# Layer-norm epsilon as a third statistics triple, edge sums shared with GpSimd, and new order tables in a four-block transformer kernel

## The chip, the cores and the metric

The kernel runs on one core of one Trainium2 chip. The metric is the time of one execution on the device in microseconds, lower is better. Engines are named as in the profile: PE is TensorE (matmuls; PEld its weight loads), DVE is VectorE, ACT is ScalarE, POOL is GpSimd, SP is SyncE, which issues most DMAs.

## The reference, cut to what matters

`x` is 128 sequences of 32 rows of 128 features; `cond_1024` has a condition vector for each sequence; the mask has 11 integers for each pair of rows. All is float32. Four layers follow one another, here with their shapes only where the change touches them:

```python
# layer 0: graph attention, two directions d, 16 heads, keys are the first 20 rows
self_feat = concat(x, cond_or_zero) @ W_self.T + b_self
for d in (0, 1):
    A = adj (transposed over rows for d == 1)[:, :, :20, :]
    vb = A @ w_bias + b_bias                      # labels of an edge, 11 weights
    aff = where(A.sum(-1) > 0, q.k / sqrt(8), -9e15) + vb
    output += softmax(aff) @ values ...
x = x + relu(output)
# layers 1, 2, 3: x = x + gate * f(norm(x) * scale + shift), twice in each
norm(x) = (x - mean) * rsqrt(var + EPS)           # EPS 1e-5, 1e-5, 1e-6, 1e-6, 1e-5, 1e-5
# f is causal attention (layer 1), attention (layer 3), or an MLP with Gelu
```

So there are four attentions (a0 and a1 of the graph, a2 causal, a3 plain) and six "blocks" j = 0 to 5, each with one layer norm.

## The kernel before, in words

The 4096 rows are cut into 8 chunks of 512 rows (16 sequences). Chunk c lives in stream c % 4: four streams have buffers and two PSUM banks each, so chunks 0 to 3 run side by side and chunks 4 to 7 follow them in the same buffers. A chunk is a fixed list of stages (`list_stages`, `chunk_stages`). Each engine runs one flat sequence of stages: the table `MERGE` has a string of digits for each engine, and each digit says which stream (4 is the setup) gives its next stage. `ORDERS` is made from it. Each engine issues in that order, and waits on semaphores for what other engines deliver. The tables are written out by hand in the sense that no code in the file makes them.

The parts that the change touches:

- *Layer norm.* DVE runs `stats` (bn_stats per tile of 128 rows, four in a chunk, L941), `aggr` (bn_aggr to mean and variance, L946) and `mean`: two small reductions, one negates the mean (L949), one adds the epsilon that lies beside the variance in the tile `mv` (L950). POOL then runs `rstd`, a power of -0.5 (L665), and `nmr`, the product with the negated mean (L668). ACT applies both (`norm`, L776), PE transposes (L1111), DVE multiplies by the scale (`modulate`, L958), POOL adds the shift (`modulate`, L675), and PE's next matmuls read that. POOL also adds base rows (`base`, L651).
- *Edges.* The grid of 32 x 4 x 11 integers of each row is loaded by DMA into a tile that shares memory with the expanded keys (`keys_gate`). POOL casts it to float (`edges` 0, L614). DVE counts each edge's labels (L876). POOL turns counts into 0 or -9e15 (L618) and multiplies the grid by the label weights (`edges` 1, L620). DVE sums again (L876), joins both with the bias (`join`, L879) and transposes for the second direction (`across`, L883). The edges of chunk c + 4 are worked out during block 5 of chunk c, after its `nmr` and before its `modulate`. The expanded keys of a0 (`expand`, POOL L638 and ACT L744) wait for the join, since they overwrite the grid.
- *Graph scores.* PE writes scores of a pair of head groups to two PSUM banks (L1072), two sequences of 8 heads by 20 keys side by side at a step of 160. DVE adds the edges in two instructions, one for each bank (`edged`, L898), then takes the maximum (`top`, L906), POOL subtracts it (`lower`, L657), ACT takes the exponential (`exp`, L767).
- *ACT evacuations of a2* (queries L731, keys L738, expand L748, gather L771) use the form Identity with a bias column that holds zeros. ACT loads a function table where exponential and Gelu alternate (at L767 and L781).
- *PE.* The `values` stages (L1099, 64 matmuls with 64 weight loads) and `scores` stages (L1072, L1079) consist of many small instructions; the others of a few large ones.

Of the kernel before, what the change touches and what calls it, by code (L numbers as in the profile page):

```python
# [14 lines left out]
P = 128  # L15
# [33 lines left out]
EPS = [1e-5, 1e-5, 1e-6, 1e-6, 1e-5, 1e-5]  # L49

# [50 lines left out]
def list_stages():  # L101
# [4 lines left out]
    for j, (kind, _, hidden, _) in enumerate(BLOCKS):  # L106
        stages += [("stats", j), ("aggr", j), ("mean", j), ("rstd", j), ("nmr", j), ("norm", j), ("modulate", j)]
# [16 lines left out]
EDGES = [("edges", 0), ("edges", 1), ("join", 0), ("across", 0)]  # L124
# [3 lines left out]
def chunk_stages(c):  # L128
# [8 lines left out]
    else:  # L137
# [7 lines left out]
    "vector": ("rowsum", "edges", "join", "across", "edged", "top", "lowered", "turn", "recip", "divide", "self_out", "graph_out",  # L145
               "stats", "aggr", "mean", "gated", "added", "modulate"),
    "scalar": ("self", "queries", "keys", "expand", "vals", "exp", "gather", "norm", "hidden"),
    "gpsimd": ("edges", "expand", "lower", "graph_sum", "rstd", "nmr", "modulate", "base"),
# [14 lines left out]
def order(engine, merge):  # L163
# [5 lines left out]
    "tensor": ("011020102410401040021412040020420233102223130202123232110212310100303113023023202320310113213031"  # L169
               "000002210020323331132120123022022122311113101321300120032133331031200222233301011201123223203012"  # L170
               "110012321333322132033310103010021223022222003230123032211010111131012121101323313012323323322323"
               "332102101322311000133130123302120312232001313131120201202001313301312032220223012011221130310300"
               "300000121312332333303302102222113032030022101131123230331002001102311233002302031032002101223013"
               "213223000212013113133133133311"),
    "vector": ("010100211200044001010142421004210024020232231020030202302022022031212130133112113321102021220100"
               "231031310103323103020300323203132231332321113222020210001123301111313300102020322233023333131111"
               "003020012222021111122223231300332001013111022313030232320203002012130233233222103200110121122233"
               "111113313232030230111133333311133323200221101012123332212020222223323213122020121313011021303100"
               "131021213131023201033003020323101232313131212302012120001211013130031300000323033223232333002301"
               "010111222220332103033002022223101121133333100003011111202331332320022030002200112020000232231013"  # L180
               "211331133311111333331320203311"),
    "scalar": ("444444014010001441102000440042222402103211222243311133220310000133333020222210113310122000103213"
               "333201322022131110123002313303123220001021103022223121101231332013231333000122022331230211010213"
               "022011113133321222221003333312121010003333323112220203213121110102000133033123022221033110103010"
               "023233303120221302300123211220331000021231110032303301231002321223010311133133"),
    "gpsimd": ("010210100202131020232403220010311300232212211321301003330132230022003111002202013311320012201221"
               "103221332103211311333000320332223200313221111113332303102213120322132302231122010311310210013003"
               "30322321121100300223323320011220022131300223032110331130203110001323133001220232113313130"),
    "sync": ("002102240113021333210230201102313002321203110212332011320313221312230033011201302302103130232012"
               "310132031"),  # L190
# [1006 lines left out]
```

## Time and profile before

| what | value |
|---|---|
| median of 3 runs (lowest, highest) | 591.34 us (586.5, 595.13) |
| the profiled execution, its own time | 593.51 us |
| its span, first to last instruction | 591.4 us |
| mean granted clock of PE | 0.899 |
| busy: PE, DVE, ACT, POOL | 86%, 77%, 63%, 57% |

All rows below come from that one profiled execution. An engine's busy time excludes waits and the issue of DMAs. "idle before, releaser" says how long the engine stood before such instructions and what ended it; "issue" there means that nothing visible ended it. The chain that ended last is followed back from the last instruction. The granted clock is in parts of full speed.

### The profile page before, as it was taken

What the parts mean: (1) busy time and instruction counts of PE and PEld (TensorE: products, weight loads), DVE (VectorE), ACT (ScalarE), POOL (GpSimd) and SP (SyncE); (2) the same over time, 40 slices, a digit from 0 to 9 for tenths busy, and PEclk for the clock granted to TensorE, in tenths of its full rate; (3) what the DMA queues carried; (4) which work ended last, traced back from release to release, by engine and by line L of the source; (5) the groups of instructions that cost most, each with busy time, mean ns of one, the idle gap of its engine ahead of it and who ended that gap; (6) DMA issues with size and microseconds to landing.
All of it is one profiled execution on the core that took longest, in us unless ns stands there. A gap on an engine that the chain in (4) does not pass through costs nothing.

```text
span 591.4 us, 21380 instructions
## 1 busy us (share of the span) xinstructions
PE 507.3 (86%) x9126; PEld 365.4 (62%) x9126; DVE 455.2 (77%) x1149; ACT 371.4 (63%) x622; POOL 339.6 (57%) x375
## 2 busy tenths in 40 slices
PE   4997798888889998569999995976879999887997
PEld 1565565664668676345857764654657876655685
DVE  6668777897787878769876884689997688889862
ACT  5865824556678879546658772435567578784852
POOL 4957755462374777549538744446644489763332
PEclk9989857697899999977999996597999999988799
DMA  8712231432024433614414123016123244351221
GB/s 292 294 30 62 61 108 27 108 79 58 31 66 109 117 101 104 177 42 120 123 57 97 37 60 93 2 45 164 24 72 79 74 107 124 93 113 48 69 73 71
DMA packets 40397, 53.38 MB, mean 90 GB/s; under 512 B 5872, under 2 KB 31216, under 8 KB 40304
## 3 DMA queue, kind: packets, MB, share of 16 engines
q1 hardware_dynamic: 39840, 51.14, 30.5%
q8 instruction: 72, 1.18, 0.9%
q10 hardware_dynamic: 432, 0.88, 0.4%
q0 software_dynamic: 32, 0.01, 0.3%
q14 instruction: 21, 0.17, 0.1%
HBM read 39.68 MB, written 2.88 MB: 72 GB/s over the span
## 4 chain that ended last, share of the span: by engine, by line
PE 62%; DVE 13%; POOL 9%; issue 8%; ACT 5%; DMA 2%; SPq 1%; DVEq 0%; POOLq 0%
PE work L1135 13%; PE work L1145 11%; PE work L1072 7%; PE work L1099 6%; PE work L1079 5%; PE work L1034 4%; PE work L1043 4%; POOL keys_gate L638 3%; PE work L1111 3%; PE work L1038 3%; DVE mx L906 2%; DMA keys_gate<-in_adj 2%; POOL xm L675 2%; PE work L1122 2%; ACT xn L776 2%
## 5 line engine op out<-in xcount | busy, mean ns | idle before, releaser
L1135 PE MATMUL work<-xm,w_layer 128*128 128x256 f32 (+1 forms) x240 | 93.2, 519 | 2.1 <-POOL xm L675 1.6
L776 ACT ACTIVATE xn<-x,nmr,rstd 128x128 f32<-128x128 f32 x192 | 78.4, 483 | 25.9 <-POOL nmr L668 25.9
L1145 PEld LDWEIGHTS work<-w_layer,prob 128*128 128x128 f32 x704 | 85.6, 196 | 13.1 <-ACT prob L781 6.7
L1145 PE MATMUL work<-w_layer,prob 128*128 128x128 f32 x704 | 89.4, 280 | 0.8 <-ACT prob L781 0.8
L781 ACT ACTIVATE prob<-work,first 128x512 f32<-128x512 f32 x88 | 59.2, 685 | 49.1 <-PE work L1135 48.5
L665 POOL TENSOR_TENSOR rstd<-veps,neg_half 128x4 f32<-128x4 f32 x48 | 48.8, 1017 | 69.3 <-DVE veps L950 69.2
L675 POOL TENSOR_TENSOR xm<-turned_in,mod 128x256 f32<-128x256 f32 x96 | 57.0, 615 | 54.1 <-DVE turned_in L958 53.7
L767 ACT ACTIVATE prob<-prob 128x640 f32<-128x640 f32 (+1 forms) x64 | 55.7, 892 | 40.3 <-POOL prob L657 34.5
L915 DVE STREAM_TRANSPOSE prob<-prob 128x1024 f32<-128x1024 f32 x64 | 77.6, 1225 | 2.3 <-ACT prob L767 2.3
L1099 PEld LDWEIGHTS work<-vbd,prob 128*32 128x32 f32 x4096 | 47.3, 120 | 39.8 <-issue 29.4
L1099 PE MATMUL work<-vbd,prob 128*32 128x36 f32 x4096 | 54.1, 211 | 20.1 <-issue 14.3
L651 POOL TENSOR_TENSOR x<-x,keys_gate 128x512 f32<-128x512 f32 x48 | 60.7, 1273 | 1.7 <-DMA keys_gate<-gates 1.7
L657 POOL TENSOR_TENSOR prob<-prob,mx 128x640 f32<-128x640 f32 x32 | 40.6, 1271 | 35.6 <-DVE mx L906 35.6
L1135 PEld LDWEIGHTS work<-xm,w_layer 128*128 128x128 f32 x240 | 43.7, 203 | 23.4 <-issue 11.5
L1072 PE MATMUL work<-keys_gate,qT 64*32 64x160 f32 x1024 | 49.8, 353 | 4.3 <-issue 1.3
L1079 PE MATMUL work<-keys_gate,qT 32*32 32x128 f32 x2048 | 41.1, 288 | 13.0 <-issue 7.3
L906 DVE TENSOR_REDUCE mx<-work 128x32 f32<-128x1024 f32 x32 | 38.9, 1216 | 16.5 <-PE work L1079 16.4
L965 DVE TENSOR_TENSOR work<-work,keys_gate 128x512 f32<-128x512 f32 x48 | 33.0, 691 | 23.4 <-PE work L1145 17.0
L958 DVE TENSOR_TENSOR turned_in<-work,mod 128x256 f32<-128x256 f32 x96 | 35.8, 414 | 18.4 <-PE work L1111 18.2
L1111 PE MATMUL work<-ident,xn 128*128 128x128 f32 x192 | 39.7, 314 | 11.3 <-ACT xn L776 10.2
L638 POOL TENSOR_TENSOR keys_gate<-turned_in,head_mask 128x1024 f32<-128x1024 f32 x16 | 30.3, 1893 | 30.4 <-ACT turned_in L738 30.4
L898 DVE TENSOR_TENSOR prob<-work,edge 128x320 f32<-128x320 f32 x64 | 28.2, 481 | 25.1 <-PE work L1072 25.1
(134 smaller groups left out, 965.2 us busy)
## 6 DMA issues: line engine op xcount, KB each, us to landing
keys_gate<-gates SPq DMA_DIRECT2D x192, 128.0 KB, 3.3
vbd<-v_ev SPq DMA_DIRECT2D x128, 72.0 KB, 2.5
keys_gate<-in_adj SPq DMA_DIRECT2D x8, 704.0 KB, 5.9
turned_in<-in_x_tok SPq DMA_DIRECT2D x8, 256.0 KB, 3.0
out_x<-x SPq DMA_DIRECT2D x8, 256.0 KB, 2.0
turned_in<-in_x_feat SPq DMA_DIRECT2D x7, 256.0 KB, 4.4
w_layer<-in_weights SPq DMA_DIRECT2D x2, 768.0 KB, 13.1
prob<-in_modw SPq DMA_DIRECT2D x1, 768.0 KB, 11.0
```

The lines of the kernel that those rows point to most:

```text
L651: pool.tensor_tensor(x[s][:], x[s][:], gate[s][:, :, 1], ALU.add).then_inc(based[s], 1)
L675: pool.tensor_tensor(turned_out[:, ts], as_seqs(xm0[s][:])[:, ts], shift[:, ts].unsqueeze(3).broadcast_to([P, T // 2, BT, S]), ALU.add).th ...
L767: act.activation(e, e, ACT.Exp).then_inc(exped[s], 1)
L776: act.activation(xn[s][:, t], x[s][:, t], ACT.Identity, scale=rstd[s][:, t:t + 1], bias=nmr[s][:, t:t + 1]).then_inc(xn_ready[s], 1)
L781: act.activation(hT[s][u], bank(s, f"h{j}.{u}"), GELU[BLOCKS[j][3]], bias=vec(HID_BIAS[j], u)).then_inc(h_ready[s], 1)
L915: dve.transpose(e, e).then_inc(turned[s], 1)
L1072: last = pe.matmul(to, qT[s][rows, q * S:(q + 1) * S], kbd_graph[s][rows, :, q * n:(q + 1) * n], start=True, stop=True)
L1079: last = pe.matmul(to[:, b * GH * n:(b + 1) * GH * n], qT[s][rows_g, q * S:(q + 1) * S], kbd[s][rows_g, :, q * n:(q + 1) * n], start=(a != ...
L1099: last = pe.matmul(out_h[S * b:S * b + S, :, head], weight, vbd[s][:, :, b * H + (PG * pair + i) * GH + h], start=True, stop=True)
L1111: last = pe.transpose(bank(s, f"xn{a}")[:, t * P:(t + 1) * P], xn[s][:, t], ident[:])
L1135: last = pe.matmul(bank(s, f"h{j}.{u}")[:, at], w[UP[j]][:, 0, u * D:(u + 1) * D], xm[s][:, at], start=True, stop=True)
L1145: last = pe.matmul(bank(s, f"y{j}")[:, t * D:(t + 1) * D], hT[s][u][:, t * P:(t + 1) * P], w[DOWN[j]][:, u], start=(u == 0 and t == 0), st ...
```

## The change

Epsilon: the statistics tile gets nine numbers a row tile, the six of bn_stats and a third triple (0, 0, 128 times epsilon), set once; bn_aggr over nine gives mean and variance with epsilon, the `mean` stage goes, and POOL negates the mean ahead of the power. Edges: DVE counts on the integer grid as it was loaded (`absent`); POOL casts, multiplies and tests in one stage (`labels`); DVE sums (`summed`); POOL joins (`join`, two instructions). Scores: PE writes at a step of 256, and DVE adds the edges of a pair in one instruction. Attention a2: ACT copies without a bias column. The order tables of all five engines are new.

```diff
-EDGES = [("edges", 0), ("edges", 1), ("join", 0), ("across", 0)]
+EDGES = [("absent", 0), ("labels", 0), ("summed", 0), ("join", 0), ("across", 0)]
...
-    "tensor": ("011020102410401040021412040020420233102223130202123232110212310100303113023023202320310113213031"
...
+    "tensor": ("010410210401420102404101420002022031221023120233023322311312010021300110323220032032013231113031"
...
-        stats = per_stream(sb, "stats", [P, T, 6])
-        mv = {eps: per_stream(sb, f"mv{n}", [P, T, 3]) for n, eps in enumerate(sorted(set(EPS)))}
-        veps = per_stream(sb, "veps", [P, T])
+        stats_all = sb("stats_all", [P, len(EPS_KINDS), NS, T, 9])
+        stats = {eps: [stats_all[:, n, s] for s in range(NS)] for n, eps in enumerate(EPS_KINDS)}
+        mv = per_stream(sb, "mv", [P, T, 2])
...
+            pool.memset(stats_all[:].rearrange("p e s t k -> p (e s t) k")[:, :, 6:8], 0.0)
+            for n, eps in enumerate(EPS_KINDS):
+                pool.memset(stats_all[:, n].rearrange("p s t k -> p (s t) k")[:, :, 8], D * eps)
...
+                if kind == "labels":
+                    pool.wait_ge(count_ready[s], count(c, 1, 1))
+                    grid = adj_f[s].rearrange("p (q l) -> p q l", l=L)
+                    pool.tensor_copy(adj_f[s], adj_f[s].bitcast(I32)).then_inc(adj_ready[s], 1)
+                    pool.wait_ge(adj_ready[s], count(c, 2, 1))
+                    pool.tensor_tensor(grid, grid, wb.unsqueeze(1).broadcast_to([P, BT * S, L]), ALU.mult
+                                       ).then_inc(adj_ready[s], 1)
+                    pool.tensor_scalar(missing, missing, 0.0, -NEG, ALU.is_le, ALU.mult)
+                if kind == "join":
+                    pool.wait_ge(dve_step[s], count(c, OWN_STEPS, OWN["summed", 0]))
+                    pool.tensor_scalar(labelled, labelled, bb, 1.0, ALU.add, ALU.mult).then_inc(label_ready[s], 1)
+                    pool.wait_ge(label_ready[s], count(c, 1, 1))
+                    pool.tensor_tensor(missing, missing, labelled, ALU.add).then_inc(edge_ready[s], 1)
...
                 if kind == "rstd":
-                    pool.wait_ge(veps_ready[s], count(c, NBLK, a + 1))
-                    pool.tensor_tensor(rstd[s][:], veps[s][:], neg_half[:], ALU.pow).then_inc(rstd_ready[s], 1)
+                    pool.wait_ge(dve_step[s], count(c, OWN_STEPS, OWN["aggr", a]))
+                    pool.tensor_tensor(neg_mean[s][:], mv[s][:, :, 0], neg_one[:], ALU.mult).then_inc(rstd_ready[s], 1)
+                    pool.tensor_tensor(rstd[s][:], mv[s][:, :, 1], neg_half[:], ALU.pow).then_inc(rstd_ready[s], 1)
...
+                    if a == 2:
+                        act.activation(qT[s][:], bank(s, f"q a{a}"), ACT.Copy, scale=SCALE).then_inc(q_ready[s], 1)
...
+                if kind == "absent":
+                    dve.wait_ge(adj_loaded[s], count(c, 16, 16))
+                    dve.tensor_reduce(flat[:, 0], grid.bitcast(I32), AX_X, ALU.add).then_inc(count_ready[s], 1)
+                if kind == "summed":
+                    chain(adj_ready, 2, 2)
+                    dve.tensor_reduce(flat[:, 1], grid, AX_X, ALU.add).then_inc(dve_step[s], 1)
...
-                    for g in range(PG):
-                        edges = edge[s][:, att, g * half:(g + 1) * half, 0:n].unsqueeze(2)
-                        dve.tensor_tensor(dst[:, g].rearrange("p (b h) m -> p b h m", b=half),
...
+                    raw = work[s][:].rearrange("p g (b q) -> p (g b) q", b=BT // PG)[:, :, 0:GRAPH_HEADS * n]
+                    edges = edge[s][:, att, :, 0:n].unsqueeze(2)
...
-                        dve.bn_aggr(mv[EPS[a]][s][:, t, 0:2], stats[s][:, t]).then_inc(dve_step[s], 1)
-                if kind == "mean":
-                    own("aggr", a)
-                    dve.tensor_reduce(neg_mean[s][:], mv[EPS[a]][s][:, :, 0:1], AX_X, ALU.add, negate=True)
-                    dve.tensor_reduce(veps[s][:], mv[EPS[a]][s][:, :, 1:3], AX_X, ALU.add).then_inc(veps_ready[s], 1)
+                        dve.bn_aggr(mv[s][:, t], stats[EPS[a]][s][:, t]).then_inc(dve_step[s], 1)
...
-                            to = work[s][S * t:S * t + S, b // half, b % half * wide:(b % half + 1) * wide]
+                            to = work[s][S * t:S * t + S, b // half, b % half * C // 2:b % half * C // 2 + wide]
```

## Rows read from the trace of the kernel before

**Rows 1.** The page, busy us, share of the span and instructions.

```profile
PE 507.3 (86%) x9126; PEld 365.4 (62%) x9126; DVE 455.2 (77%) x1149; ACT 371.4 (63%) x622; POOL 339.6 (57%) x375
```

**Rows 2.** The page, the chain that ended last, by engine.

```profile
PE 62%; DVE 13%; POOL 9%; issue 8%; ACT 5%; DMA 2%; SPq 1%; DVEq 0%; POOLq 0%
```

**Rows 3.** Five of 40 equal windows: length, busy us (instructions), granted clock, DMA.

```profile
core 0: us, PE busy (x) PEld busy (x) DVE busy (x) ACT busy (x) POOL busy (x), PEclk, DMA share, GB/s
...
14.80:29.60 14.80, 13.53 (x80) 7.89 (x79) 9.77 (x12) 12.85 (x23) 13.64 (x9) 0.96 0.76 293
...
118.30:133.10 14.80, 13.27 (x358) 9.84 (x358) 13.88 (x43) 8.69 (x15) 9.57 (x11) 1.00 0.32 79
...
266.10:280.90 14.80, 14.34 (x226) 8.62 (x227) 13.94 (x20) 9.76 (x17) 13.57 (x13) 0.72 0.42 121
...
487.90:502.70 14.80, 13.66 (x78) 9.81 (x78) 12.66 (x65) 12.80 (x25) 13.79 (x20) 1.00 0.48 124
...
532.30:547.00 14.70, 11.04 (x316) 8.28 (x302) 13.51 (x38) 6.46 (x12) 5.14 (x5) 0.90 0.15 47
```

**Rows 4.** The chain in order of time: start us, us, what.

```profile
80.86 0.07 DVE neg_mean L949
...
131.58 1.02 POOL rstd L665
...
545.83 0.16 DVE neg_mean L949
...
545.99 0.07 DVE veps L950
```

**Rows 5.** Groups by line and form on POOL: busy us, mean ns, idle before.

```profile
L675 POOL TENSOR_TENSOR xm<-turned_in,mod 128x256 f32<-128x256 f32 x96 | 57.0, 615 | 54.1 <-DVE turned_in L958 53.7
...
L620 POOL TENSOR_TENSOR keys_gate<-keys_gate,edge_w 128x1408 f32<-128x1408 f32 x8 | 23.7, 2957 | 0.5
...
L614 POOL CAST keys_gate<-keys_gate 128x1408 f32<-128x1408 int32 x8 | 10.9, 1357 | 5.2 <-DMA edge_w<-in_edge_w 4.1 <-DMA keys_gate<-in_adj 1.1
...
L668 POOL TENSOR_TENSOR nmr<-neg_mean,rstd 128x4 f32<-128x4 f32 x48 | 9.6, 200 | 3.5
...
L618 POOL TENSOR_SCALAR edge<-edge 128x128 f32<-128x128 f32 x8 | 5.2, 649 | 14.7 <-DVE edge L876 14.4
```

**Rows 6.** The same view, on DVE.

```profile
L876 DVE TENSOR_REDUCE edge<-keys_gate 128x128 f32<-128x1408 f32 x16 | 25.6, 1604 | 8.0 <-POOL keys_gate L620 4.9 <-POOL keys_gate L614 3.0
L906 DVE TENSOR_REDUCE mx<-prob 128x32 f32<-128x640 f32 x32 | 25.5, 803 | 0.3
...
L946 DVE BATCH_NORM_AGGREGATE mv<-stats 128x2 f32<-128x6 f32 x192 | 18.0, 156 | 1.2
...
L879 DVE SCALAR_TENSOR_TENSOR edge<-edge,edge_w 128x128 f32<-128x128 f32 x8 | 5.4, 670 | 0.1
```

**Rows 7.** DVE in order of time: start us, us, instruction.

```profile
28.58 0.84 DVE L898 TENSOR_TENSOR prob<-work,edge 128x320 f32<-128x320 f32 x2
...
270.53 0.34 DVE L879 SCALAR_TENSOR_TENSOR edge<-edge,edge_w 128x128 f32<-128x128 f32 x1
...
278.79 1.22 DVE L879 SCALAR_TENSOR_TENSOR edge<-edge,edge_w 128x128 f32<-128x128 f32 x1
```

**Rows 8.** The same view, on POOL.

```profile
24.44 2.31 POOL L638 TENSOR_TENSOR keys_gate<-turned_in,graph_mask 128x1280 f32<-128x1280 f32 x1
...
278.59 2.54 POOL L651 TENSOR_TENSOR x<-x,keys_gate 128x512 f32<-128x512 f32 x2
```

**Rows 9.** Groups by line and form, on ACT.

```profile
L781 ACT ACT_TABLE_LOAD x18 | 23.1, 1283 | 0.3
...
L731 ACT ACTIVATE qT<-work,qb_col 128x512 f32<-128x512 f32 x32 | 21.7, 686 | 38.6 <-PE work L1034 38.6
...
L759 ACT ACTIVATE v_ev<-work 128x512 f32<-128x512 f32 x16 | 9.5, 595 | 4.1 <-PE work L1043 3.9
```

**Rows 10.** Who waited for whom on PE: total us, times, longest.

```profile
PE work L1099 <- issue: 14.3, 8, 2.7
```

**Rows 11.** PE in order of time, with the idle time before.

```profile
251.89 0.64 PE L1079 MATMUL work<-keys_gate,qT 32*32 32x128 f32 x6 [5.16 <-issue]
```

## What the change should do to the time, predicted before it ran

> **What bounds the kernel now.** I read four views, from the whole to the part. The page's busy line first: TensorE is the fullest engine, with VectorE behind it and ScalarE and GpSimd well under two thirds [rows 1]. The chain that ended last says the same with more force: TensorE carries 62% of it, VectorE 13%, GpSimd 9%, ScalarE 5%, and 8% is "issue", time in which nothing that the profile shows was awaited [rows 2]. The span in 40 equal windows then tells where the other engines take over: VectorE is busy 13.0 us or more of 14.8 in eight windows, from 118.30 to 532.30, and GpSimd in three, from 14.80 to 487.90 [rows 3]. In 266.10 to 280.90, where the first four chunks hand over to the last four, both are full at once, and the clock granted to TensorE is 0.72, a mix of its two levels, 2.4 and 1.2 GHz [rows 3]. So this is a TensorE kernel with stretches in which VectorE or GpSimd decides, and a microsecond taken off VectorE is worth a microsecond only in about a fifth of the span (8 of 40).
>
> **Part 1: the two "mean" reductions go, a negation on GpSimd comes.** 48 pairs (6 blocks by 8 chunks) of small VectorE reductions go. On the chain ten such pairs stand, from 80.86 to 545.99; a whole pair takes 0.16 + 0.07 = 0.23 us [rows 4], and the ten come to 2.0 us. So 48 x 0.23 = 11.0 us of VectorE go, 2.0 of them on the chain. In their place GpSimd does one more 128x4 product ahead of the power; the nearest row is the nmr product, 0.200 us [rows 5]. 48 of them are 9.6 us of GpSimd. The power is on the chain at six places (one is 131.58 [rows 4]), so 6 x 0.2 = 1.2 come back. Chain: -2.0 + 1.2 = -0.8; bounds -2.0 (GpSimd overlaps it) and +1.0 (it queues ahead of other work as well). The aggregate reads nine numbers where it read six, 0.156 us each, 192 times [rows 6]; by the slope between reductions of 640 and 1408 elements, (1.604 - 0.803) / 768, about 1 ns an element [rows 6], that is 0.6 us in all, in proportion to the numbers read it would be 15 us. I take the first, since an instruction of six numbers at 156 ns is nearly all fixed cost.
>
> **Part 2: one edge sum for a pair.** 64 additions of 320 elements become 32 of 640. Two of them together take 0.84 us [rows 7]; the nearest single VectorE row of 640 elements takes 0.803 [rows 6]. 32 x 0.04 = 1.3 us of VectorE; bounds 0 and, if the second fixed cost is gone wholly, 5.
>
> **Part 3: edges.** VectorE loses the join, eight of 0.670 us, 5.4 us [rows 6]; the two reductions of 1.604 stay, the first now on int32 data (bounds: the same, or 1.36 us longer, the time of GpSimd's cast of that grid [rows 5], which would be 8 x 1.36 = 11 us; I take the same, since both read four bytes an element). GpSimd gets the join as a scalar step of 0.649 and a 128x128 sum, which no row has; between 0.200 for 4 elements and 0.615 for 256 it comes to 0.40 [rows 5]. So 8 x 1.05 = 8.4 us. The join on VectorE took 0.34 us at 270.53 and 1.22 at 278.79, the latter from the start of a GpSimd sum at 278.59 to just after its first half ended [rows 7, 8]. The Trainium skill, "SBUF — State Buffer", "Who interferes with whom", says that a VectorE instruction with two SBUF inputs is fully blocked by a GpSimd instruction that reads SBUF and started first. By that rule, which these two rows bear out, the join was dear on VectorE because of GpSimd, and moving it takes the whole 5.4 away. The same skill's "GPSIMD Engine Reference", "Engine selection", speaks against the move: a two-input elementwise step is about twice as slow on GpSimd; by it the join would cost 8 x 2 x 0.34 = 5.4 us there, under the 8.4 above.
>
> **VectorE's sum.** 11.0 + 1.3 + 5.4 = 17.7 us go. 2.0 of it is counted on the chain; the other 15.7 count in a fifth of the span: -3.1. Bounds 0 (hidden everywhere behind TensorE) and -15.7. **GpSimd's sum.** 9.6 + 8.4 = 18.0 come; 1.2 is counted, 16.8 x 3/40 = +1.3. Bounds 0 and +16.8.
>
> **Part 4: the handover waits.** The cast, which ran on GpSimd as soon as the grid had landed, now follows VectorE's first reduction, and cast, product and test make one block of 1.36 + 2.96 + 0.65 = 4.97 us [rows 5]. Behind it stands the join, which waits at the head of GpSimd's queue for VectorE's second sum, 1.6 us. In the new GpSimd table nothing lies between block and join for chunks 5 and 7, one modulation (two of 0.615) for chunk 6, three small stages and a modulation for chunk 4. So GpSimd stands about 1.6 + 1.6 + 0.4 = 3.6 us there, with base sums and modulations behind it, and TensorE's next matmuls wait on modulations. Against it, the path per stream is no longer: before, power 1.0, nmr 0.2, cast 1.36, reduction 1.6, test and product 3.6, second sum 1.6, join 0.67; after, the reduction runs beside power and nmr, then 4.97, 1.6, 1.05. I take half, +1.8; bounds 0 and +16 (third rival). At the start, chunk 0's expand began at 24.44 [rows 8] behind three casts, two tests and two products, 11.3 us; now it stands behind two blocks and a join, 11.0, but the first block begins one reduction later: 11.0 + 1.6 - 11.3 = 1.3, of which half is late for TensorE, +0.7; bounds -0.3 and +1.6.
>
> **Part 5: ScalarE.** 24 plain evacuations of attention 2 become copies without a pointer: 0.686 to 0.595 at best [rows 9], -2.2 us. Counting the changes between exponential and Gelu in the two ScalarE tables gives 30 table loads before and 32 after; each is 1.283 us [rows 9], +2.6. Together +0.4 on an engine with 5% of the chain: 0.
>
> **Part 6: the new orders.** TensorE waited for "issue" in nine long spells, eight on the value matmuls (14.3 us) and one of 5.16 at 251.89 on score matmuls [rows 10, 11], 19.5 us. All stand inside or behind stages of many small matmuls (a value stage is 128 TensorE instructions, a score stage 64 to 144). In the old table I count runs of such stages with nothing between: six reach 400 instructions, up to 640; in the new one two do, up to 544. What runs hold above 256 instructions falls from 1664 to 1088, by 35%. 35% of 19.5 is 6.8; I take -5, as some of the nine stand in shorter runs that remain. Bounds -13 (two thirds) and +6 (new places take over the stalls). Less standing also lets the granted clock stay up: -1.5, an estimate, about a third of what 266.10 to 280.90 lost, 14.34 x 0.28 = 4.0 [rows 3]; bounds -6 and +4. The Trainium skill, "Runtime: NRT & Kernel Launch", "Instruction fetch mechanics", has instructions refilled in blocks of 256 while the engine runs, with the crossing mostly hidden; by that rule the order of stages would give nothing here, and the sum would be 6.5 us higher. The waits of up to 5.16 us show that it isn't hidden everywhere in this program.
>
> **The sum.** -0.8 - 3.1 + 1.3 + 1.8 + 0.7 + 0 - 5 - 1.5 = -6.6 us, about. The profiled execution took 593.51 us (span 591.4), so 586.9; it lies 2.2 above the median of the runs, 591.34. Carried to the median: **584.7, say 585**.
>
> **Rivals.** *The orders do more.* Half of the issue waits go (-10) and VectorE's relief counts by half (-8): with the rest (-0.8 + 1.3 + 1.8 + 0.7 - 1.5) -16.5, 575. For it: four long runs fewer, and VectorE full in the windows where TensorE is not; against it: the longest wait followed an interleaved place, with values, a norm, values and scores. *Nothing comes back.* The freed VectorE time lies beside TensorE's, and the issue waits only move: -0.8 + 1.3 + 1.8 + 0.7 - 3.1 is 0, so 591. For it: TensorE's 62% of the chain. *GpSimd decides at the handover.* If GpSimd reaches each block late, each of the four handovers pays the cast (1.36), the wait at the join (1.6) and the join (1.05), 4.0 us, 16 in all, and the clock falls after it (+4); with half the gains (-5) 606. For it: 266.10 to 280.90, GpSimd already full; against it: the path per stream is no longer. It decides from the point where the modulations behind a join hold up TensorE's matmuls for longer than they do now.
>
> **Chances.** The forecast 0.47 (its own range 578 to 591), orders 0.23, nothing 0.18, GpSimd 0.12. A change of 2% (11.8 us: 579.5 or 603.2) is about what can be told from none. Faster by more: the orders' case and the forecast's lower edge, 0.26; slower: most of GpSimd's, 0.10; within, 0.64. The range runs from 570, under the orders' case, to 602, into GpSimd's.
>
> **What would show it.** Right: no mean rows, and the power starts within 0.3 us of the last aggregate; VectorE near 437 us busy, GpSimd near 358; edge sums near 0.80; the join's wait on GpSimd near 4 us; 32 table loads; TensorE's issue waits near 14 us. Wrong: issue waits as before or in new places, GpSimd idle behind VectorE's second edge sum by over 8 us, aggregates at 0.2 us or more, a mean granted clock that moved by over 0.03 either way.

## The result, and the profile after

The changed kernel takes 569.32 us (median of 4 runs, 564.56 to 571.46); the kernel before took 592.14 in the 4 runs beside it. The ratio is 0.961, with an interval of 0.952 to 0.971: it is faster, by 22.8 us where the forecast had 6.6, and just under the range. Here and below, ratios and their intervals compare the fast executions alone (those within 1.5% of a kernel's fastest one) and are left out where only one was fast, while microseconds are medians of all executions.

The profiled execution took 564.56 us with a span of 562.8 at a granted clock of 0.924, against 591.4 at 0.899. First the page's busy line and its chain by engine:

```profile
PE 493.3 (88%) x9126; PEld 358.4 (64%) x9126; DVE 439.4 (78%) x1013; ACT 367.2 (65%) x624; POOL 352.6 (63%) x435
...
PE 63%; DVE 12%; POOL 9%; ACT 8%; issue 6%; DMA 1%; ACTq 0%; DVEq 0%; POOLq 0%
```

Beside [rows 1]: TensorE executes the same 9126 matmuls, so its work is unchanged, yet it was busy for 14.0 us less (507.3 to 493.3), which with the same instructions goes with the higher clock, and it stood idle for 14.6 us less (591.4 - 507.3 = 84.1 before, 562.8 - 493.3 = 69.5 after). Those two are the 28.6 us by which the spans of these two executions differ. VectorE lost 15.8 us and GpSimd gained 13.0. In the chain [rows 2] "issue" gives way most (8 to 6%), VectorE, DMA and SP's queue by a point each; ScalarE takes 3 points more and TensorE one.

The groups by line, engine and form that answer to [rows 5, 6 and 9]:

```profile
L669 POOL TENSOR_TENSOR neg_mean<-mv,neg_one 128x4 f32<-128x4 f32 x48 | 9.6, 200 | 70.2 <-DVE mv L961 69.9
...
L913 DVE TENSOR_TENSOR prob<-work,edge 128x640 f32<-128x640 f32 x32 | 25.9, 815 | 22.6 <-PE work L1083 22.4
L961 DVE BATCH_NORM_AGGREGATE mv<-stats_all 128x2 f32<-128x9 f32 x192 | 19.1, 162 | 1.5
...
L893 DVE TENSOR_REDUCE edge<-keys_gate 128x128 f32<-128x1408 int32 x8 | 12.8, 1600 | 0.0
L896 DVE TENSOR_REDUCE edge<-keys_gate 128x128 f32<-128x1408 f32 x8 | 12.8, 1600 | 5.1 <-POOL keys_gate L618 5.0
...
L737 ACT ACTIVATE qT<-work 128x512 f32<-128x512 f32 x8 | 4.8, 596 | 20.4 <-PE work L1045 20.4
...
L625 POOL TENSOR_TENSOR edge<-edge 128x128 f32<-128x128 f32 x8 | 3.6, 454 | 0.7
L623 POOL TENSOR_SCALAR edge<-edge,edge_w 128x128 f32<-128x128 f32 x8 | 3.0, 372 | 4.4 <-DVE edge L896 4.3
```

No operation is a surprise. The edge sum of a pair takes 0.815 us, the aggregate of nine numbers 162 ns where one of six took 156, and the reduction of integers as long as that of floats (1600 ns both). The join on GpSimd is 0.372 + 0.454 = 0.83 us.

The waits of TensorE and of GpSimd (engine, line, what was waited for: us in all, times, longest):

```profile
PE work L1110 <- issue: 10.0, 7, 2.7
...
PE work L1090 <- issue: 1.7, 1, 1.7
```

```profile
POOL keys_gate L616 <- DVE edge L893: 12.6, 4, 8.3
...
POOL edge L623 <- DVE edge L896: 4.3, 3, 1.7
```

The issue waits came to 11.9 us; the long ones [rows 10, 11] had been 19.5, and all of them 22.9. The wait at the join is 4.3 us in all over eight chunks, not at each of them. With the 12.6 us ahead of the cast, GpSimd stood 16.9 us for VectorE's edge sums; the kernel before stood 14.4 us for them, at its test (L618 in [rows 5]).

### The profile page after: what moved, and what is told of

It is laid out like the page before. It is cut to its first block, busy times and chain, and to the rows that moved or that the text cites. A ratio compares the mean times of both kernels' runs of the same rounds, so it can differ in the third digit from the quotient of the medians.

```text
span 562.8 us, 21306 instructions
## 1 busy us (share of the span) xinstructions
PE 493.3 (88%) x9126; PEld 358.4 (64%) x9126; DVE 439.4 (78%) x1013; ACT 367.2 (65%) x624; POOL 352.6 (63%) x435
## 4 chain that ended last, share of the span: by engine, by line
PE 63%; DVE 12%; POOL 9%; ACT 8%; issue 6%; DMA 1%; ACTq 0%; DVEq 0%; POOLq 0%
PE work L1146 12%; PE work L1156 11%; PE work L1083 7%; PE work L1110 6%; PE work L1045 5%; PE work L1090 4%; PE work L1122 4%; PE work L1049 3%; PE work L1054 3%; DVE prob L930 3%; ACT xn L793 3%; POOL xm L680 2%; POOL keys_gate L618 2%; PE work L1133 2%; DVE mx L921 2%
## 5 line engine op out<-in xcount | busy, mean ns | idle before, releaser
L1146 PE MATMUL work<-xm,w_layer 128*128 128x256 f32 (+1 forms) x240 | 87.8, 495 | 2.7 <-POOL xm L680 2.7
L1146 PEld LDWEIGHTS work<-xm,w_layer 128*128 128x128 f32 x240 | 41.4, 193 | 24.2 <-issue 15.4
L669 POOL TENSOR_TENSOR neg_mean<-mv,neg_one 128x4 f32<-128x4 f32 x48 | 9.6, 200 | 70.2 <-DVE mv L961 69.9
L1083 PE MATMUL work<-keys_gate,qT 64*32 64x160 f32 x1024 | 44.6, 328 | 7.2 <-ACT v_ev L771 4.7
L670 POOL TENSOR_TENSOR rstd<-mv,neg_half 128x4 f32<-128x4 f32 x48 | 48.8, 1017 | 0.0
L1083 PEld LDWEIGHTS work<-keys_gate,qT 64*32 64x32 f32 x1024 | 32.8, 117 | 17.8 <-issue 7.4
```

Source lines behind the costliest of these rows:

```text
L1083: last = pe.matmul(to, qT[s][rows, q * S:(q + 1) * S], kbd_graph[s][rows, :, q * n:(q + 1) * n], start=True, stop=True)
L1146: last = pe.matmul(bank(s, f"h{j}.{u}")[:, at], w[UP[j]][:, 0, u * D:(u + 1) * D], xm[s][:, at], start=True, stop=True)
```

## The experiments

None of these kernels leaves out any of the computation. The kernel before was run in every batch; over the 102 of its executions in them the mean is 588.8 us. Each batch has its own runs of it, and ratios are against those.

### The operations in the old order

**All new operations in the old tables.** Each new stage stands where the stage that it replaces stood; the join, now on GpSimd, follows its `labels` at once.

```diff
-    "gpsimd": ("010011002021210224032330201203301103222102211123030100313332...
+    "gpsimd": ("001101002202110202332403220010311300232212211321301003330132...
```

> All new operations (statistics triple, shared edge sums, one edge addition for a pair, copies in attention 2), with the order tables of before; only where a stage is new does it get a place (labels where the second edge stage stood on GpSimd, the join right behind it). Theory O (the orders carry the gain): 585 to 594 us, ratio 0.985 to 1.005, issue waits of TensorE 18 to 25 us as before. Theory D (VectorE's 16 us of relief carry it): 568 to 578, ratio 0.96 to 0.98.

Measured: 609.52 us against 588.39, ratio 1.044 (1.003 to 1.085). All that the change does to instructions makes this kernel slower as long as the order is the old one, by 21 us in the medians, which neither theory had; the interval leaves open by how much.

**The parts one at a time**, each put alone into the kernel before.

```diff
-        stages += [("stats", j), ("aggr", j), ("mean", j), ("rstd", j), ...
+        stages += [("stats", j), ("aggr", j), ("rstd", j), ...
```

> Only the layer norm of the change (nine statistics, no mean reductions, the negation on GpSimd) in the kernel before, with its order tables. Theory O: 588 to 592 us, ratio 0.995 to 1.0. Theory D: 578 to 584, ratio 0.978 to 0.988, VectorE 10 us less busy.

Measured, the layer norm alone: 588.24, ratio 1.004 (0.989 to 1.020). It gains nothing.

```diff
-    steps = {"edged": PG, "top": 1, "recip": 1, "stats": T, "aggr": T}
+    steps = {"edged": 1, "top": 1, "recip": 1, "stats": T, "aggr": T}
```

> The kernel before with the single edge addition for a pair (score step 256) alone, in its own order tables. If the single addition is what made the operations without the edges slower: 592 to 597 us, 1 to 2% above the kernel before. If not: within 3 us of it.

Measured, the single addition for a pair with its step of 256: 594.74 against 587.91, ratio 1.007 (1.002 to 1.013).

```diff
-                    act.activation(qT[s][:], bank(s, f"q a{a}"), ACT.Identity, scale=SCALE, bias=qb_col[:, a:a + 1]
+                        act.activation(qT[s][:], bank(s, f"q a{a}"), ACT.Copy, scale=SCALE).then_inc(q_ready[s], 1)
```

> The kernel before with the copies of attention 2 alone (no bias column), in its own order tables. If the copies are what made the operations without the edges slower: 592 to 597 us. If not: within 3 us of the kernel before, ScalarE 2 us less busy.

Measured, the copies of attention 2 alone: median 594.76, 576.14 to 596.69 in 6 runs, no ratio. Inconclusive.

```diff
-EDGES = [("edges", 0), ("edges", 1), ("join", 0), ("across", 0)]
+EDGES = [("absent", 0), ("labels", 0), ("summed", 0), ("join", 0), ("across", 0)]
```

> Only the edge stages of the change (count on the integer grid, labels and join on GpSimd) in the kernel before, with its order tables. Theory O and theory D: 588 to 594 us, ratio 0.995 to 1.005. My third rival (GpSimd decides at the handover): 598 to 606, as the join then stands at the head of GpSimd's queue for all four chunks of the handover.

Measured, the edge stages alone: 604.24 against 588.39, ratio 1.043 (1.007 to 1.078). These 15.9 us are three quarters of the loss of all operations together.

```diff
     steps = {"edged": 1, "top": 1, "recip": 1, "stats": T, "aggr": T}
-        if kind in steps or kind == "summed":
+        if kind in steps or (kind, a) == ("edges", 1):
```

> The kernel before, its order tables and its edge stages, with the new layer norm, the single edge addition and the copies of attention 2. If the old tables hide VectorE's freed 12 us wholly, as the layer norm alone showed: 585 to 590 us, within 3 us of the kernel before. If the single addition is worth something there: 580 to 585.

Measured, all but the edges in the old tables: 594.99 against 585.50, ratio 1.016 (1.007 to 1.025). So operations that take 11.3 us off VectorE (455.2 to 443.9 busy in this run) bring no gain there. That they cost something is not shown: in the two profiles, whose clocks are close (0.899 and 0.905), the first output store is issued at 296.3 us before and at 296.0 here, and from there to the end both take as long (295.1 and 295.6 us). With the edges alone the first store comes at 304.9 us, with all operations at 305.3, and the rest takes 294.4 and 293.8. So in the profiles the whole loss, some 9 us, comes with the edges and lies before the first store.

**Where the edges lose it.** GpSimd in the kernel with the edges alone, at the handover, in order of time (start us, us, instruction, idle before it and what ended that):

```profile
260.56 1.36 POOL L614 CAST keys_gate<-keys_gate 128x1408 f32<-128x1408 int32 x1 [8.35 <-DVE edge L878]
262.00 2.95 POOL L616 TENSOR_TENSOR keys_gate<-keys_gate,edge_w 128x1408 f32<-128x1408 f32 x1
265.05 0.66 POOL L618 TENSOR_SCALAR edge<-edge 128x128 f32<-128x128 f32 x1
268.20 0.37 POOL L621 TENSOR_SCALAR edge<-edge,edge_w 128x128 f32<-128x128 f32 x1 [2.50 <-DVE edge L881]
268.66 0.45 POOL L623 TENSOR_TENSOR edge<-edge 128x128 f32<-128x128 f32 x1
269.07 1.04 POOL L667 TENSOR_TENSOR rstd<-veps,neg_half 128x4 f32<-128x4 f32 x1
270.18 0.20 POOL L670 TENSOR_TENSOR nmr<-neg_mean,rstd 128x4 f32<-128x4 f32 x1
```

and TensorE of the same execution:

```profile
270.96 4.02 PE L1112 MATMUL work<-ident,xn 128*128 128x128 f32 x12 [9.27 <-ACT xn L778]
```

GpSimd stands 8.35 us for VectorE's count with the cast behind it, which before ran as soon as the grid had landed; then 2.50 us for VectorE's sum. Two powers stand behind the join, ScalarE's norms wait for them, and TensorE stands 9.27 us for those norms. The same place in the kernel before, GpSimd and then TensorE:

```profile
260.90 0.65 POOL L618 TENSOR_SCALAR edge<-edge 128x128 f32<-128x128 f32 x1 [8.30 <-DVE edge L876]
```

```profile
266.41 4.02 PE L1111 MATMUL work<-ident,xn 128*128 128x128 f32 x12 [4.40 <-ACT xn L776]
```

So the long wait for the count was there already. What the edges add is what now stands behind it: the cast (1.36), the wait for the sum (2.50) and the join (0.8), and TensorE's wait for the norms grows by 4.9 us. That is the third rival's mechanism, near its price for one handover (4.0); its 16 us for four is more than the 9 that the profiles show before the first store.

**The join later in GpSimd's queue**, in the old tables, so that norms pass it.

```diff
-    "gpsimd": ("001101002202110202332403220010311300232212211321301003330132...
+    "gpsimd": ("010011002022110202323403220010311300232212211321301003330132...
```

> The kernel before with the new edge stages alone, as in the run of the edges alone, but with GpSimd's join a place or more later in its queue (after one other stage for six chunks, four for one, none for chunk 5), as the new table has it. If the 16 us that the edges alone cost are GpSimd standing at the join: 588 to 594 us, join's wait under 8 us (it was 15.6). If they come from the block of 5 us that must follow VectorE's first count: 598 to 606, the wait for the count near 23 us as before.

Measured: 607.95 against 588.70, ratio 1.036 (1.019 to 1.053): no help. Its waits on GpSimd, after those of the edges alone:

```profile
POOL keys_gate L614 <- DVE edge L878: 23.1, 5, 10.2
POOL edge L621 <- DVE edge L881: 15.6, 8, 5.0
```

```profile
POOL keys_gate L614 <- DVE edge L878: 19.3, 5, 10.2
POOL edge L621 <- DVE edge L881: 5.0, 1, 5.0
```

The wait at the join went from 15.6 to 5.0 us, but the block in front still stands 19.3 us for the first count, as VectorE's table gives that count late (the kernel before stood 14.4 for it). In the old order it is not one stage that stands wrongly.

### The same operations in the new order

**The changed kernel again, and without one part.**

> The changed kernel itself, beside the three others of this job. Both theories: 0.955 to 0.975 of the kernel before.

Measured: 571.78 against 593.76, ratio 0.971 (0.961 to 0.981). Against the kernel with the same operations in the old tables that is some 38 us in the medians.

```diff
-        stages += [("stats", j), ("aggr", j), ("rstd", j), ...
+        stages += [("stats", j), ("aggr", j), ("mean", j), ("rstd", j), ...
```

> The changed kernel with the old layer norm (mean reductions on VectorE, put right behind each aggregate) and the bias columns in attention 2; orders, edge stages and the single edge addition as in the change. Theory O (the orders, with the freed VectorE time worth a fifth): 2 to 4 us above the changed kernel. Theory P (the orders make VectorE's time count, so that its 11 us are worth half or more under them): 5 to 9 us above it.

Measured, with the old layer norm and the bias columns: 576.09, ratio 0.984 (0.977 to 0.992), 4.3 us over the changed kernel.

```diff
-    steps = {"edged": 1, "top": 1, "recip": 1, "stats": T, "aggr": T}
+    steps = {"edged": PG, "top": 1, "recip": 1, "stats": T, "aggr": T}
```

> The changed kernel with two edge additions for a pair, the score step of 160, and the bias columns in attention 2; all else as in the change. Theory O and my sum: 0 to 2 us above the changed kernel (1.3 us of VectorE). Theory P: 1 to 3 us above it.

Measured, with two additions for a pair, the old step and the bias columns: 575.34, ratio 0.983 (0.974 to 0.991), 3.6 us over it.

> The new order tables and the new edge stages, but the old layer norm (two mean reductions on VectorE, put right behind each aggregate), the old pair of edge additions, and the bias columns in attention 2. Theory O: 570 to 578 us, ratio 0.965 to 0.98. Theory D: 583 to 593, ratio 0.985 to 1.0, as the 12 us of VectorE time that the layer norm gives back are missing.

Both edits at once, so that of the new operations only the edges are left. Measured: 576.74 against 588.39, ratio 0.990 (0.983 to 0.997). In the new order the relief of VectorE by both parts is worth 5 to 7 us in the medians (576.7 against 571.8 and 569.3); the intervals of the last two runs touch that of the changed kernel.

**Where in the tables.** All new operations; the tables are the new ones over one stretch of stages and elsewhere the old ones, with the join in its later place (the digits of TensorE's table at the cut stand for all; the other engines' tables are cut at the same place).

```diff
-               "110012321333322132033310103010021223022222003230...
+               "110102323132332103331101203100322230202213302302...
```

> All new operations; the new order tables up to the stages that TensorE's first 195 of 510 reach (before the handover), the old ones (join later) from there. If the orders gain at the handover: 590 to 600 us. If they gain everywhere alike: 580 to 588.

New up to TensorE's first 195 of 510 stages, then old: 596.68, no ratio.

> All new operations; the old order tables (join later) up to the same stages, the new ones from there. If the orders gain at the handover: 570 to 578 us. If they gain everywhere alike: 578 to 586.

Old up to there, then new: 577.25 against 588.70, ratio 0.984 (0.978 to 0.989).

> All new operations; the new order tables only for the stages between TensorE's 195th and 330th of 510, which hold the handover from the first four chunks to the last four with their edges, the old tables (join later) before and after. If the handover carries the tables' gain: 578 to 586 us, against 595 with old tables from there on and 578 with new ones from there on. If the part after it carries as much: 586 to 592.

New from stage 195 to 330 alone, the handover: 582.34 against 585.50, ratio 0.997 (0.992 to 1.002). So with the same instructions: 609.5 (old), 582.3 (new at the handover), 577.3 (new from there on), 570 (new throughout). The handover alone carries 27 of the 38 us in the medians.

**The new order behind the handover, without the edges.** The kernel with all but the edges, its tables the new ones after TensorE's first 330 stages.

```diff
-3213000212013113133133133311"),
+32022102131133133233331111"),
```

> As the run of the operations without the edges, but with the new order tables from the stages after TensorE's first 330 of 510, where the edges are long done. If the new tables are better by themselves in the last third: 5 to 9 us below the run without them. If their gain is only the edge stages' cost that they avoid: within 3 us of it.

Measured: 588.13 beside 594.99 for the old tables, ratio to the kernel before 1.000 (0.994 to 1.007). A gain of 7 us in the medians, though the two intervals just overlap. In the two profiles it lies where the tables are identical (the first store is issued at 288.62 and at 295.97 us), and the rest takes 297.9 and 295.6 us. So it is not shown that the last stretch of the tables gains by itself; what differs ahead of it is taken up under the long runs below.

**The join's place in the new order.** The changed kernel, with the join behind its block on GpSimd for all chunks.

```diff
-    "gpsimd": ("010011002021210224032330201203301103222102211123030100313332...
+    "gpsimd": ("001101002201210224033230201203301103222102211123030100313332...
```

> The changed kernel with GpSimd's join right behind its labels block for every chunk. If the join's place is what the new orders save: 578 to 586 us. If not: 568 to 574, with 2 to 4 us more of waiting at the join.

Measured: 581.95 against 588.70, ratio 0.992 (0.984 to 0.999), some 12 us over the changed kernel in the medians. Its waits, GpSimd and then TensorE:

```profile
POOL keys_gate L615 <- DVE edge L892: 13.5, 5, 8.6
POOL edge L622 <- DVE edge L895: 13.5, 8, 2.6
```

```profile
PE work L1109 <- issue: 9.3, 7, 2.8
...
PE work L1121 <- ACT xn L792: 7.5, 2, 6.5
```

One wait of 1.7 us for each of eight chunks (13.5), where the changed kernel has 4.3 in three, and TensorE stands 6.5 us for norms at one place. The first output store is issued at 300.8 us instead of 284.5; from the first to the last store both take 275.7 us (576.5 - 300.8, and 560.3 - 284.5 = 275.8). All of the loss lies before the first store, but not all of it at the handover. TensorE's 3151st matmul, still ahead of it, starts at 207.1 us instead of 198.3: 8.8 of the 16.3 us are lost by then, among the first four chunks, whose joins moved as well. The kernel with the old layer norm, whose joins were not moved, is as late there (207.5 us), so these 8.8 us are not shown to be the join's. That leaves 7.5 us at the handover. GpSimd in the changed kernel at this place:

```profile
239.84 0.20 POOL L669 TENSOR_TENSOR neg_mean<-mv,neg_one 128x4 f32<-128x4 f32 x1 [1.35 <-DVE mv L961]
239.99 1.02 POOL L670 TENSOR_TENSOR rstd<-mv,neg_half 128x4 f32<-128x4 f32 x1
...
242.35 1.36 POOL L616 CAST keys_gate<-keys_gate 128x1408 f32<-128x1408 int32 x1
243.79 2.96 POOL L618 TENSOR_TENSOR keys_gate<-keys_gate,edge_w 128x1408 f32<-128x1408 f32 x1
246.83 0.66 POOL L620 TENSOR_SCALAR edge<-edge 128x128 f32<-128x128 f32 x1
...
251.77 1.19 POOL L680 TENSOR_TENSOR xm<-turned_in,mod 128x256 f32<-128x256 f32 x2 [0.31 <-DVE turned_in L969]
252.93 0.37 POOL L623 TENSOR_SCALAR edge<-edge,edge_w 128x128 f32<-128x128 f32 x1
253.39 0.45 POOL L625 TENSOR_TENSOR edge<-edge 128x128 f32<-128x128 f32 x1
```

and VectorE:

```profile
239.47 0.29 DVE L961 BATCH_NORM_AGGREGATE mv<-stats_all 128x2 f32<-128x9 f32 x3
239.68 1.57 DVE L893 TENSOR_REDUCE edge<-keys_gate 128x128 f32<-128x1408 int32 x1
...
248.02 1.60 DVE L896 TENSOR_REDUCE edge<-keys_gate 128x128 f32<-128x1408 f32 x1
```

The count ends at 241.25, 1.1 us before GpSimd comes to the cast; in between GpSimd has a base sum and the end of a norm to do. The sum ends at 249.62, 3.3 us before GpSimd comes to the join, with a modulation and, in the rows left out, two norms between. Neither cast nor join has a wait behind its row. In the old order the same instructions had 8.35 and 2.50 us of standing before them, above.

**The same kernels at one clock.** The granted clock differs between these kernels, and over the executions of the kernel before 0.01 of it goes with 4.5 us (last section). The last column is an estimate: the mean time, carried to a clock of 0.915 by that slope. Single executions scatter by about 3 us around it, the batches of the kernel before by 1.

| kernel | median, us | mean clock | at 0.915, us |
|---|---|---|---|
| before (102 executions) | 588.5 | 0.911 | 586.8 |
| edges alone, old tables | 604.2 | 0.899 | 598.2 |
| all new operations, old tables | 609.5 | 0.892 | 597.8 |
| all but the edges, old tables | 595.0 | 0.905 | 589.7 |
| single addition alone, old tables | 594.7 | 0.900 | 588.6 |
| new order at the handover | 582.3 | 0.917 | 582.6 |
| new order from the handover on | 577.3 | 0.916 | 578.5 |
| changed, join early | 582.0 | 0.910 | 579.8 |
| changed, old layer norm | 576.1 | 0.909 | 573.2 |
| changed, two additions | 575.3 | 0.912 | 572.3 |
| changed (10 executions) | 569.9 | 0.917 | 570.7 |

At one clock the new tables are worth 27 us with the same operations, 15 of them at the handover; the new operations cost 11 us in the old tables, all of it with the edges; the join's place is worth 9, and each of the two parts in the new order 2, within the scatter. The three kernels with the new edge stages in the old order have a mean clock of 0.893 over 14 executions, where the kernel before had 0.911 over the 44 beside them. The lower clock may thus be a result of the standing. No run separates the two, so the medians and this column are two readings of the same runs.

### The long runs of small matmuls

The forecast put the worth of the new tables into TensorE's waits for issue. In the kernel before, seven stages of TensorE's table alone were moved into the six runs of 400 and more small instructions, so that no run is longer than 352.

```diff
-    "tensor": ("01102010241040104002141204002042023310222313020212323211021231...
+    "tensor": ("01102010241040104002141204002042023310222313021022323211021031...
```

> The kernel before with seven single stages of TensorE's table moved into the middle of its six runs of 400 or more small instructions, so that none holds more than 352; nothing else is changed. If the long runs cause the issue waits, as my step on the orders has it: issue waits fall from 23 us to 12 to 17, time 5 to 8 us below the kernel before. If the waits come from elsewhere (instructions that arrive late while other transfers run): issue waits 19 to 25, time within 3 us of the kernel before.

Measured: 583.39 against 593.76, ratio 0.994 (0.987 to 1.000). The waits of TensorE:

```profile
PE work L1111 <- ACT xn L776: 14.4, 7, 4.4
PE work L1099 <- issue: 8.5, 6, 2.4
...
PE work L1079 <- issue: 7.4, 3, 5.4
```

The waits for issue at the value matmuls fell from 14.3 [rows 10] to 8.5 us, and all of them from 22.9 to 16.4. But TensorE's idle time, span less busy time, fell only from 84.1 to 82.7: its wait for norms grew from 10.2 to 14.4. Nor does the count of the forecast tell the waits: what runs hold above 256 instructions is 480 here and 1088 in the changed kernel, with 16.4 and 11.9 us of issue waits. The table puts the kernels side by side, each from its profile:

| kernel | span | PE idle | of it issue | the rest |
|---|---|---|---|---|
| before | 591.4 | 84.1 | 22.9 | 61.2 |
| runs split | 585.6 | 82.7 | 16.4 | 66.3 |
| edges alone, old tables | 599.3 | 94.7 | 15.6 | 79.1 |
| all new operations, old tables | 599.0 | 94.7 | 19.7 | 75.0 |
| changed, join early | 579.0 | 83.5 | 10.7 | 72.8 |
| changed | 562.8 | 69.5 | 11.9 | 57.6 |

The kernel with the early join has fewer issue waits than the changed one and is 16 us longer in span; that with the edges alone has a third fewer than before and is longer. From the old tables to the new ones, with the same operations, TensorE's idle time falls by 25.2 us, 7.8 of it issue; most is waiting for other engines. From the kernel before to the changed one it falls by 14.6, and 11.0 of that is issue.

**The longest of these waits.** The split did not remove the wait of 5.16 us at the handover [rows 11]; there it is

```profile
251.19 0.64 PE L1079 MATMUL work<-keys_gate,qT 32*32 32x128 f32 x6 [5.39 <-issue]
```

What it is worth can be read from two kernels above whose tables are the same up to stage 330 of TensorE: all but the edges in the old tables, and the same with the new order behind the handover. In one this wait is long, in the other short:

```profile
251.57 0.64 PE L1087 MATMUL work<-keys_gate,qT 32*32 32x128 f32 x6 [4.99 <-issue]
252.14 3.78 PE L1143 MATMUL work<-xm,w_layer 128*128 128x256 f32 x6
...
266.34 4.03 PE L1119 MATMUL work<-ident,xn 128*128 128x128 f32 x12 [4.55 <-ACT xn L789]
```

```profile
246.61 0.41 PE L1087 MATMUL work<-keys_gate,qT 32*32 32x128 f32 x6 [1.04 <-issue]
246.96 1.99 PE L1143 MATMUL work<-xm,w_layer 128*128 128x256 f32 x6
...
259.00 4.03 PE L1119 MATMUL work<-ident,xn 128*128 128x128 f32 x12 [4.56 <-ACT xn L789]
```

At 240 us the second kernel is 1.0 us ahead, behind the wait 5.0, at the norms 7.3, and at the first store still 7.35. Behind the long wait the granted clock was 0.65 (251.57 to 259.55), a mix of its two levels, 1.2 and 2.4 GHz, behind the short one 1.00 (246.61 to 252.19), and the same six matmuls took 3.78 and 1.99 us. So this wait does carry time, with the slower matmuls behind it. In the profiles of the eleven kernels with the old order at this place it is between 0.8 and 5.8 us; in those of the eight kernels with the new order there TensorE has no issue wait at the handover. What makes it long or short is not known.

So the issue waits at the value matmuls did not carry the time when they were split, and the longest one, at the handover, does.

## Why the prediction was right and wrong

The direction was right, and what was said of single instructions held: no mean rows; the power starts 0.23 us after the last aggregate (239.47 + 0.29 to 239.99); VectorE 439.4 us busy (437 foretold); edge sums 0.815 us (0.80); the reduction of integers as long as of floats; the copies at 596 ns (595); 32 table loads. GpSimd came out at 352.6, not 358; the join, at 0.83 us and not 1.05, is 1.8 us of that.

**Part 4 held for this order only.** The join's wait was put at 3.6 us with a cost of 1.8, and 16 as its bound. The wait was 4.3, with the orders as they are. But with the old tables the edges cost 15.9 us in the medians (11 at one clock, some 9 before the first store in the profiles), and with the new ones the early join some 12 (9 at one clock; in the profiles 7.5 lie at the handover). The third rival was not wrong in its mechanism, though its 16 us look too many; the new tables are what keeps it off.

**Parts 1 to 3, VectorE's fifth.** The layer norm was taken at about -2 in all (-0.8 on the chain and a fifth of VectorE's rest, less GpSimd's part). In the old order it gave nothing, and nor did all operations but the edges. In the new order the medians give it some 4 and the single addition some 4, where 0.3 was counted; at one clock each is 2, which cannot be told from the forecast. A fixed share of the span was thus too much in the old order; whether it was too little in the new one is not shown.

**Part 6 is the step that failed.** "-5" for the orders counted one thing that an order sets, the waits for issue, by the length of runs of small matmuls. The new tables are worth 38 us with the operations as they are (27 at one clock). The waits for issue did fall, from 22.9 to 11.9 us, near the bound of two thirds rather than the 5 taken. But run length does not tell them, and the split runs show that taking 6.5 us of them away leaves TensorE's idle time where it was; only the longest one, at the handover, is seen to carry time (7.3 us with the slower clock behind it). What the term left out is what an order does to waits between engines: of the 25.2 us of idle time that the new tables take from TensorE, 17.4 are not issue. The Trainium skill, "Runtime: NRT & Kernel Launch", "Instruction fetch mechanics", has the cost of the refills mostly hidden, and the forecast set it aside on waits of up to 5.16 us. The waits are real, but no run shows that they are such refills. What the new tables are worth lies in large part at the handover (27 of 38 in the medians, 15 of 27 at one clock). Three things are seen to go there: the join stands behind other work, VectorE's count is done when GpSimd comes to the cast, where the kernel before too had stood 8.30 us for it, and the long issue wait is gone. How the gain divides among them was not measured.

With it failed the form of the sum. Orders and operations were priced as terms that add: -6.5 with the clock, and -0.1 for all the rest. Alone the operations are +21 (+11 at one clock), and together with the tables about -16 at one clock, -19 to -23 in the medians, so that neither has a price of its own. No run has the new tables throughout without the new edge stages, or one engine's new table without the others'. "Clock, -1.5" has its sign right; it is in the section on the hardware.

What stays open: how the gain at the handover divides; the 5 us behind it (582.3 to 577.3) and the 7 ahead of it (577.3 to 570), of which it is only known in which stretch of the tables they lie; and whether the lower clock of the slower kernels is a cause of their time or a result of their standing. The operations without the edges, and the single addition alone, come out about 1% slower in the old order, but within 3 and 2 us of the kernel before at one clock.

## What to carry to other kernels

When a change moves work between engines and also rewrites the order in which each engine issues, price the two together: go through the queue of the engine that takes the work, write down what each waiting instruction has at its head and who stands behind it, and ask whether the other engine's result is ready when it gets there. A wait without a visible reason is not always a gain in store: see whether the work behind it comes earlier where the wait is short, and which wait ends next, before counting it. And an operation's worth on an engine that is nearly full is to be measured in the order in which it will run.

## What the runs showed of the hardware

The kernel before ranges over more than 20 us (576.06 to 597.72 in the first batch alone), and this follows the granted clock of TensorE: over its 102 executions (0.881 to 0.943) a line through them falls by 4.5 us for each 0.01 of clock, with a correlation of -0.89. At a clock of 0.915 that line gives a span of 584.8 us for the kernel before, and those of the changed kernel 567 to 570. The mean clock was 0.911 before and 0.917 after, worth 0.6 x 4.5 = 2.7 us by the slope, so about 15 to 18 us of the gain are not the clock's, if a clock that differs between two kernels is worth what it is within one. The two profiles shown, at 0.899 and 0.924, make it look larger than the medians.
